# Layer 1's first steps in another order: y of chunks 0 and 1 ahead of the projections of parts 2 to 4

### Which function is being tuned?

```python
delta = softplus(x @ Wdelta + bdelta)
A_log = -softplus(A)
B_bar = delta * (x @ Wb + bb)
A_log_cum = clip(cumsum(delta * A_log, axis=1), -20, 20)
shifted = concat([zeros, A_log_cum[:, :-1]], axis=1)
h = exp(A_log_cum) * cumsum(B_bar * exp(-shifted), axis=1)
x1 = layernorm(x + h @ Wc + bc + x @ Wd + bd)
xr = mu_r * x1 + (1 - mu_r) * x1_prev
xk = mu_k * x1 + (1 - mu_k) * x1_prev
r = sigmoid(xr @ W_r.T)
out = r * (square(relu(xk @ W_k.T)) @ W_v.T)
x2 = layernorm(x1 + out)
# then layer 2: attention with batch norm over all tokens, and a routed feed-forward block
```

### Which lines change?

In each engine's list the work of parts 2 to 4 is moved. TensorE runs the delta projection of part 2 after y of chunk 0 instead of ahead of the steps, the b projection of part 1 ahead of the steps, that of part 2 after `turn_x1` of step 1, and the delta projections of parts 3 and 4 at steps 2 and 3 instead of 0 and 1. ScalarE runs softplus of parts 2, 3 and 4 at steps 0, 3 and 3 instead of ahead of the steps and at steps 0 and 2, and the first `h_high` at step 3 instead of 2. VectorE runs the maximum, addition and sums of these parts at matching places. No operation is added or left out in the source.

```diff
--- before.py
+++ after.py
@@ -422,15 +422,14 @@
             delta_pre(1)
             e.wait_ge(wd_ready, 4)
             y_x(0, 0)
-            delta_pre(2)
+            b_pre(1)
             e.wait_ge(wst_ready, 5)
             e.wait_ge(wc4_ready, 3)
             e.wait_ge(h_ones_set, 2)
             e.wait_ge(edges_set, EDGES)
             steps([
-                (3, r_pre), (("later", 5), b_pre), (("part", 0, 19), raw_v), (("part", 1, 0), b_pre),
-                (("part", 1, 19), raw_v), (("part", 2, 1), b_pre), (0, y), (("part", 3, 0), delta_pre), (3, value),
-                (("part", 4, 1), delta_pre), (1, turn_x1), (("part", 0, 21), turn_weights), (2, k_pre), (6, gram),
+                (3, r_pre), (("later", 5), b_pre), (("part", 0, 19), raw_v), (("part", 1, 19), raw_v), (0, y),
+                (("part", 2, 0), delta_pre), (("part", 4, 3), delta_pre), (3, value), (1, turn_x1), (("part", 2, 1), b_pre), (("part", 0, 21), turn_weights), (2, k_pre), (("part", 3, 2), delta_pre), (6, gram),
                 (6, turn_x2)
             ])
             e.wait_ge(dn_in, 16)
@@ -546,16 +545,13 @@
             exp_neg(0)
             soft_ln(1)
             exp_pos(0)
-            soft_abs(2)
-            soft_exp(2)
             exp_neg(1)
-            soft_ln(2)
             exp_pos(1)
             steps([
-                (3, tanh_r), (("part", 4, 2), softplus), (0, squares), (("later", 2), h_high),
-                (("part", 2, 2), h_high), (("part", 3, 0), softplus), (1, copy_x1), (("later", 4), exp_neg),
-                (2, relu_k), (("part", 2, 1), exp_pos), (5, norm2), (("part", 2, 0), exp_neg), (6, copy_x2),
-                (("later", 4), exp_pos), (0, norm1), (("part", 0, 21), copy_weights)
+                (("part", 2, 3), h_high), (3, tanh_r), (("part", 3, 3), softplus), (0, squares), (("part", 2, 0), softplus),
+                (("later", 2), h_high), (1, copy_x1), (("part", 4, 3), softplus), (("part", 2, 1), exp_neg),
+                (("later", 4), exp_neg), (2, relu_k), (5, norm2), (6, copy_x2), (("later", 4), exp_pos), (0, norm1),
+                (("part", 2, 1), exp_pos), (("part", 0, 21), copy_weights)
             ])
             e.wait_ge(up_in, 16)
 
@@ -715,19 +711,17 @@
             soft_add(1)
             decay_sums(1)
             decay_b(1)
-            soft_max(2)
             shifted_early(1)
             state_sums(1)
-            soft_add(2)
             state_early(1)
+            soft_sum(2)
             decay_sums(2)
             e.wait_ge(cols_in, 16)
             steps([
-                (("scan", 4), decay_b), (("part", 2, 3), h_low), (("part", 0, 5), center_bp),
-                (("scan", 5), decay_sums), (3, square_k), (2, mix), (4, stats2), (("part", 0, 20), center_late),
-                (("part", 2, 0), shifted_early), (("later", 2), h_low), (("part", 2, 2), state_early),
-                (("part", 4, 2), soft_sum), (3, gate), (("part", 3, 1), soft_sum),
-                (("scan", 3), state_sums), (3, residual)
+                (("part", 2, 1), decay_b), (("later", 4), decay_b), (("part", 2, 3), h_low), (("part", 0, 5), center_bp),
+                (3, square_k), (2, mix), (("part", 3, 3), soft_sum), (("scan", 5), decay_sums), (4, stats2),
+                (("part", 4, 3), soft_sum), (("part", 0, 20), center_late), (("part", 2, 1), shifted_early),
+                (("later", 2), h_low), (("part", 2, 2), state_early), (3, gate), (("scan", 3), state_sums), (3, residual)
             ])
             e.wait_ge(gram_mm, NCH)
             e.tensor_scalar(m["gram"][:, :], GP[:, 0:P + 1], 1.0 / NTOK, None, ALU.mult).then_inc(gram_out, 1)
```

### What did one profiled run look like?

How to read it: one execution, slowest core, us unless ns; L and a number is a source line. 1 busy time by engine, 2 the same in 40 slices (tenths; PEclk the granted TensorE clock), 3 DMA queues, 4 the chain that set the end, 5 groups by cost and what they waited for, 6 DMA issues and landing times. The chain is left out here.

```text
span 218.9 us, 3947 instructions; the slowest of 8 cores (213.8 to 218.9 us)
## 1 busy us (share of the span) xinstructions
PE 199.4 (91%) x1182; PEld 147.2 (67%) x1182; DVE 163.0 (74%) x451; ACT 143.4 (66%) x431; POOL 118.3 (54%) x151
## 2 busy tenths in 40 slices
PE   7379999996999999999999978999999899999990
PEld 6146677985879988898977755958887454554450
DVE  2467649999998899999989935256999535588925
ACT  3245689996969998899986568447999522322200
POOL 7450144499956899777775335442999411130402
PEclk9955699999699999999999999979999999999997
DMA  5999771400140002300000000000000029994011
GB/s 124 298 322 231 232 254 46 102 5 1 38 99 14 1 0 60 88 0 3 0 1 0 3 1 1 0 3 0 1 0 0 3 58 200 216 214 92 4 44 49
DMA packets 8741, 15.38 MB, mean 70 GB/s; under 512 B 1707, under 2 KB 5520, under 8 KB 8080
## 3 DMA queue, kind: packets, MB, share of 16 engines
q1 hardware_dynamic: 8210, 14.62, 25.5%
q0 software_dynamic: 112, 0.39, 1.1%
q10 hardware_dynamic: 398, 0.12, 0.3%
HBM read 12.58 MB, written 0.59 MB: 60 GB/s over the span
## 5 line engine op out<-in xcount | busy, mean ns | idle before, releaser
L1263 POOL TENSOR_TENSOR relu_sq<-relu 128x512 f32<-128x512 f32 x23 | 24.6, 1088 | 23.6 <-ACT relu L1214 23.5
L1214 ACT ACTIVATE relu<-bank 128x512 f32<-128x512 f32 x36 | 20.6, 597 | 16.7 <-PE bank L1113 16.4
L1133 PE MATMUL bank<-hid,dn 128*128 128x512 f32 x64 | 30.2, 594 | 0.0
L381 PE MATMUL bank<-squares,k_sq 128*128 128x128 f32 x128 | 18.0, 284 | 3.7 <-DVE k_sq L639 3.5
L489 ACT ACTIVATE square_unused<-bank 128x128 bf16<-128x128 f32 x64 | 17.1, 303 | 5.0 <-PE bank L330 3.6
L497 ACT ACTIVATE x_tok<-bank,rstd 128x128 f32<-128x128 f32 x64 | 18.2, 368 | 3.2 <-issue 2.4
L752 POOL TENSOR_SCALAR var_eps<-square_sum 128x4 f32<-128x4 f32 x16 | 3.1, 193 | 31.2 <-ACT square_unused L489 31.2
L134 POOL TENSOR_TENSOR norm_rstd<-norm_var_eps,norm_power 128x4 f32<-128x4 f32 x16 | 18.8, 1175 | 2.0
L1374 DVE TENSOR_TENSOR hid<-bank,relu_sq 128x512 f32<-128x512 f32 x16 | 10.9, 691 | 12.0 <-PE bank L1128 12.0
L149 ACT ACTIVATE x_tok<-z,norm_rstd 128x128 f32<-128x128 f32 x56 | 17.9, 398 | 3.0 <-POOL norm_rstd L134 3.0
L761 POOL TENSOR_TENSOR diff<-x_ch_sb 128x512 f32<-128x512 f32 x16 | 19.2, 1197 | 1.2 <-ACT x_ch_sb L503 1.2
(11 more groups left out here) (217 smaller groups left out, 488.9 us busy)
## 6 DMA issues: line engine op xcount, KB each, us to landing
weights_wide<-combine_rows SPq DMA_DIRECT2D x8, 512.0 KB, 13.1
x_ch<-in_xT SPq DMA_DIRECT2D x3, 1024.0 KB, 12.8
h_stacked<-h_hi SPq DMA_DIRECT2D x24, 64.0 KB, 2.0
up_raw<-in_up SPq DMA_DIRECT2D x1, 1152.0 KB, 20.8
dn<-in_dn SPq DMA_DIRECT2D x1, 1152.0 KB, 23.9
x_ch<-in_xT SPq DMA_DIRECT2D x2, 512.0 KB, 6.9
h_stacked<-h_lo SPq DMA_DIRECT2D x12, 64.0 KB, 2.1
squares<-in_squares SPq DMA_DIRECT2D x1, 512.0 KB, 10.0
```

The lines of the kernel that those rows point to most:

```text
L381: last = e.matmul(VP[:, k * P:(k + 1) * P], k2[p][:, k * P:(k + 1) * P], sq("W_v"), start=True, stop=True)
L1133: e.matmul(O[c][:, :], m["dn"][:, j, :], src[:, :], start=(g % NB == 0), stop=(g in (NB - 1, NB2 - SB - 1)), skip_group_check=True).then_i ...
L1214: e.activation(r[g % NR][:, :], U[g % 3][:, :], ACT.Relu).then_inc(s_r, 1)
L1263: e.tensor_tensor(h2[g % NH][:, :], r[g % NR][:, :], r[g % NR][:, :], ALU.mult).then_inc(s_h2, 1)
```

### How fast was the old version?

| | |
|---|---|
| time, median of 3 runs | 220.12 us (219.59 to 221.14) |
| the profiled execution's own time | 221.27 us |
| its span, slowest of 8 cores | 218.9 us (213.8 to 218.9) |
| busy: PE, DVE, ACT, POOL | 91%, 74%, 66%, 54% |
| 10 to 20 us: PE, DVE, ACT busy | 8.22, 7.51, 4.63 us |
| 20 to 30 us: PE, DVE, ACT busy | 9.79, 4.86, 6.75 us |
| 40 to 50 us: PE, DVE, ACT busy | 9.63, 9.81, 9.28 us |
| granted clock 10 to 20, 20 to 30, 30 to 40 us | 0.58, 0.74, 1.00 |

### What happened to the run time?

Slower: a run takes 4.1% more time than it did.

The kernel after takes 229.6 us (228.6 to 230.2) against 220.2 us before, 9.4 us more: ratio 1.041, 95% interval [1.037, 1.045]. The forecast was 221.0 us, in a range of 216.5 to 224.5 us.

What follows compares the result with a forecast made beforehand. TensorE, ScalarE and VectorE together bound the early stretch, TensorE alone from 60 us. Gain 1.2 to 3 us, against 2.6 us of loads and about 1.5 us of crowding: likeliest +0.9 us, 221.0 us, range 216.5 to 224.5 us.

Steps and rivals of the forecast that it cites:

- the early order: First steps: y of chunk 0's last products start near 14.5 us instead of 17.65; 1.2 to 3 us gained early.
- the table loads: ScalarE, around softplus of parts 3 and 4 behind the first tanh: two loads more, 2.56 us lost.
- the second tanh 2 us late: ScalarE: the second tanh was expected about 2 us later than before.
- VectorE 1.5 us late: VectorE, waiting for the logarithms: about 1.5 us late when the full loop begins.
- some of it caught up: Some of the lateness of the second tanh and VectorE is caught up in later holes; no size given.
- 1.5 us of crowding: The sum's second loss beside 2.6 us of loads: about 1.5 us lost to crowding.
- the gain at y of chunk 0 was handed back: Steps 2 and 3: work of parts 3 and 4 comes back there, returning most of the 3 us.
- The way to a faster kernel that was named: VectorE's holes before 31 us filled, 2.06 us k_sq wait and clock loss gone: near 216.8 us; over 1% faster, 0.22.

### Why was the prediction wrong?

The change made the kernel 4.1% slower (229.6 against 220.2 us); about even (221.0 us) was forecast. Two things cost, and each alone makes the kernel before about 5 us slower: four more table loads of ScalarE (225.3 us), and the early order, in which part 2's remaining steps stand later (225.1 us). Below, times inside the kernel are means over the eight cores where "the mean core" is named, and otherwise those of the slowest core. The value products are those that read `k_sq`, the gram products those of the gram matrix, the first of which starts at 56.3 us in the mean core of the kernel before.

**First cause: the table loads, named but counted as two.** The forecast saw that softplus of parts 3 and 4 now stands behind the first tanh, and charged two loads, 2.56 us: one for the logarithm, one for the next tanh. The trace has four, 5.12 us, because the exponential of part 4 loads its table again behind the logarithm of part 3, and the logarithm behind it once more. Before the first tanh all these functions share the table that the kernel loads by hand at its start. With four loads added to the kernel before, behind its first tanh, it took 225.3 us, 5.0 us more (the three operations that call for them take 0.20 us each). With the four loads alone taken out of the changed kernel (its first tanh a copy), it took 225.4 us, 4.2 us less.

The Trainium skill, ScalarE: Activation LUTs, section "Table sets: the hidden batching unit", gives the rule "Batch activation calls by **set**, not by function". The trace agrees: with both softpluses put ahead of the first tanh the four loads were gone, and the changed kernel took 226.8 us in place of 229.6 us. The same section of the Trainium skill has one load for a logarithm followed by an exponential. Here the logarithm of part 3, the exponential of part 4 and the logarithm of part 4 each cost a load of 1.28 us, once the tanh had replaced the table loaded by hand. The Trainium skill also states, on that page under "What ACT_TABLE_LOAD costs", that a switch costs about 2.66 us with a drain. By that the four would cost some 10.6 us, an estimate from that page of the Trainium skill. The trace differs: a load lasts from 42.40 to 43.68 us, the exponential starts at 43.69 us, and the operation ahead ended at 42.38 us. The measurement decides.

**What the loads hold up.** The forecast had the second tanh 2 us late and VectorE 1.5 us late, some of it caught up. The second tanh starts at 50.92 us, where it starts at 42.30 us in the kernel before. `k_relu` of chunk 1 stands behind three of the loads on ScalarE, and its square stands on VectorE behind the addition that waits for the last logarithm. TensorE waited 5.57 us for it, where it had not waited before. The eight products behind that wait took 2.07 us instead of 1.11 us: the granted clock was 0.50 from 49.70 to 51.50 us, which is 1.2 GHz of 2.4. Nothing was caught up. From the first value product to the first gram product the mean core had 2.1 us more lost to clock and 4.8 us more idle, and was 6.9 us later.

**Second cause, of about the same size: the early order, booked as a gain.** The forecast gave 1.2 to 3 us for y of chunk 0 ahead of part 2's projection. y did come 1.7 us earlier in the mean core. But with this half of the change alone (y of chunk 0 first, part 2's steps later, parts 3 and 4 as before) the kernel took 225.1 us, 4.8 us more. The step that failed is that only the products between x and y were looked at; the later places of part 2's other steps were put at nothing. Part 2's b projection went behind y of chunk 1 and the transposes, and VectorE, which works in the order of its list, stood 9.17 us in front of it, with the first xk behind. This one entry moved alone in the kernel before gave 224.1 and 225.0 us, about 4 us more. Putting it back in this half left 223.6 to 225.4 us, and putting back the first exponential too left 223.9 us: the traces then show VectorE waiting for that exponential, and next for `h_hi`, which is also a step later, and TensorE waiting up to 3.81 us for x of part 3, which it now reached sooner. So the late place of the b projection is shown to cost by itself, and putting it back is shown not to be enough. That `h_hi` and x hold the rest is read from the traces and wasn't tested.

How the late b projection costs its 4 us is open in part. TensorE waits only 1.29 us for xk in the kernel with that entry alone moved. Its mean core reaches the first value product 3.9 us late, with 2.5 us more lost to half clock and 1.1 us more idle. The half clock up to that mark differs between the eight cores of the kernel before too, from under 2 to over 6 us. Whether VectorE's wait causes the additional half clock, no run shows.

**The two halves together.** With only parts 3 and 4 moved the kernel before took 225.3 us, 5.0 us more, in a single execution. 5.0 and 4.8 us make 9.8, near the 9.4 us measured. But with part 2's b projection and first exponential put back in the whole change, it stayed at 229.9 to 230.9 us. In the whole change the late projections of parts 3 and 4 have made room ahead of y of chunk 1, and the first xk is 1.2 us early in the mean core, not late. What the traces show in that place is clock: up to the first value product the changed kernel loses 5.0 us to half clock, the kernel with only parts 3 and 4 moved 2.9 us, and the changed kernel is 2.0 us later at that mark. That is an account from traces and not a test. Why the clock stays low longer in that order, and how it differs so much between the cores of one run, stays open.

**The sum was small even by its own terms.** 1.2 to 3 us gained against 2.6 us of loads and 1.5 us of crowding make the kernel 1.1 to 2.9 us slower. The forecast of 0.9 us lies below that, with only "some of it is caught up" to cover the difference. The terms that it had wrong are the loads (2.6 us booked, 4.2 to 5.0 us measured) and above all the early order (1.2 to 3 us of gain booked, 4.8 us of cost measured).

**What held.** The loads were a right suspect, and the gain at y of chunk 0 was handed back. The way to a faster kernel that was named, VectorE's early holes filled and the 2.06 us wait for `k_sq` at step 6 gone, did not come: VectorE has more of them (it is busy 4.93 us from 30 to 40 us, where it was busy 8.44 us), and the changed kernel still waits 2.29 us there.

**What is left of the 9.4 us.** Without the loads the changed kernel is still 2.1% [1.5, 2.6] slower, some 4.5 us. The early order alone, without the late softpluses, costs as much (2.2% [1.5, 2.9]). So the softpluses' own work at step 3, without its loads, adds nothing that these times can show. The trace without the loads has a wait of 2.93 us for the same `k_sq`, behind the softpluses, and 2.3 us more half clock up to the first value product. These two weren't separated by a run.

### What carries over to other kernels?

Before a function is moved on ScalarE, write down the sequence of functions around the new place and count every change of table, inside the moved group too: a helper of exponential and logarithm that was free under one table cost one load the first time it ran behind the tanh, two the second time, and one more for the next tanh. With engines that work through lists, follow a moved stage to everything that waits for it and to everything that stands behind those waiters; here an earlier start of one product was worth nothing, as the next stages of the same chain had moved back. The hole of 5.57 us on TensorE cost its length and, behind it, products at half speed (1.0 us more for eight of them).

### What did the runs show of the hardware?

- A table load costs 1.28 us in every place where it stood, and its neighbours follow within 0.02 us. Four of them, called for by three operations of 0.20 us, cost 5.0 us of kernel time on an engine that is busy 66% of the span.
- A wait of 5.5 to 5.6 us, behind products at full clock, was followed by products at half speed on all eight cores. In the kernel before, the 2.06 us wait for `k_sq` at step 6 in six cores was followed by half speed too (0.51 granted from 55.90 to 57.50 us in the slowest core); the 1.62 us wait in the other two cores was not (1.00 from 52 to 56 us).
- In one and the same run of the kernel before, one core had the full clock from 20 to 30 us and another 0.74; their first xk products start at 28.7 and 32.4 us, and their spans are 213.8 and 218.9 us. Up to the first value product they lose 3.0 and 6.1 us to half clock. A change of some 2 us in the first steps can't be read from one core.
